# Ternary weights made on VectorE in two passes each, and the identity reloaded ahead of the inverses' transfers

## What was changed

VectorE makes both ternary weights: a compare (`is_le` the negative threshold) into a temporary, then one instruction that compares (`is_ge`) and subtracts. Three of the four passes are placed between `thresholds` and the right side of the last head, the fourth behind that right side. The semaphore `s_wt` counts to 6 instead of 8. In SyncE's program the load of the identity moves from behind the eight reads into `xinv` to ahead of them and of the wait for `s_xfree`, and the scratch `scr_x` gets two slots.

```diff
--- before.py
+++ after.py
@@ -176,7 +176,7 @@
         inv_rowsv = inv_rows.rearrange("p (g h s) -> p g h s", g=QUADS, h=2)
 
 
-        scr_x = nc.dram_tensor("scr_x", (QB, 2, PARTS, HALF // 2, HALF), F32).ap()
+        scr_x = nc.dram_tensor("scr_x", (2, QB, 2, PARTS, HALF // 2, HALF), F32).ap()
 
 
         s_const, s_x, s_gin = sem("s_const"), [sem(f"s_x_in{h}") for h in range(2)], sem("s_gin")
@@ -324,17 +324,17 @@
                     tail_loads()
 
                 sp.wait_ge(s_sub, at["sub"])
-                sp.dma_start(scr_x.rearrange("b a g c t -> (b a g) (c t)"),
+                sp.dma_start(scr_x[n.slot].rearrange("b a g c t -> (b a g) (c t)"),
                              sub_x[:].rearrange("p c t -> p (c t)")).then_inc(s_xout, 16)
                 sp.wait_ge(s_xout, at["x_out"])
+                if last >= 1:
+                    sp.dma_start(sub_x[:].rearrange("p c t -> p (c t)"), io["eye"]).then_inc(s_eye, 16)
                 sp.wait_ge(s_xfree, at["x_out"])
                 for b in range(QB):
                     for par in range(2):
                         sp.dma_start(xinv[b * HALF + par:(b + 1) * HALF:2, :, b * HALF:(b + 1) * HALF],
-                                     scr_x[b, par].rearrange("g c t -> c g t")).then_inc(s_xin, 16)
-                if last >= 1:
-                    sp.dma_start(sub_x[:].rearrange("p c t -> p (c t)"), io["eye"]).then_inc(s_eye, 16)
-                else:
+                                     scr_x[n.slot, b, par].rearrange("g c t -> c g t")).then_inc(s_xin, 16)
+                if not last:
                     sp.wait_ge(s_zlo, NK)
                     sp.dma_start(b1c, io["b1"]).then_inc(s_tl, 16)
                     sp.dma_start(b2r, io["b2"].broadcast_to([P, D])).then_inc(s_tl, 16)
@@ -405,19 +405,7 @@
             pool.wait_ge(s_sub, SUBS * NK)
             sum_squares(Step(NK - 2))
 
-            def ternary(i):
-                w = (w1, w2)[i].rearrange("p a b -> p (a b)")
-                out = (w1q.rearrange("p k f -> p (k f)"), w2q[:].rearrange("p f d -> p (f d)"))[i]
-                pool.wait_ge(s_wt, 2 + 3 * i)
-                nc.gpsimd.tensor_scalar(wtmp, w, wsum[:, 4 + i:5 + i], None, ALU.is_le).then_inc(s_wt, 1)
-                pool.wait_ge(s_wt, 3 + 3 * i)
-                nc.gpsimd.tensor_scalar(w, w, wsum[:, 2 + i:3 + i], None, ALU.is_ge).then_inc(s_wt, 1)
-                pool.wait_ge(s_wt, 4 + 3 * i)
-                nc.gpsimd.tensor_tensor(out, w, wtmp, ALU.subtract).then_inc(s_wt, 1)
-
-            ternary(0)
             sum_squares(Step(NK - 1))
-            ternary(1)
 
             def values(t):
                 pool.wait_ge(s_sr, t + 1)
@@ -756,6 +744,17 @@
                     nc.vector.tensor_tensor(sub_x[:, 0:c, s + 1:], sub_x[:, 0:c, s + 1:], sub_t[:, 0:c, 0:r],
                                             ALU.subtract).then_inc(s_sub, 1)
 
+            def compare_low(i):
+                w = (w1, w2)[i].rearrange("p a b -> p (a b)")
+                dve.wait_ge(s_wt, 2 + 2 * i)
+                nc.vector.tensor_scalar(wtmp, w, wsum[:, 4 + i:5 + i], None, ALU.is_le).then_inc(s_wt, 1)
+
+            def compare_high(i):
+                w = (w1, w2)[i].rearrange("p a b -> p (a b)")
+                out = (w1q.rearrange("p k f -> p (k f)"), w2q[:].rearrange("p f d -> p (f d)"))[i]
+                dve.wait_ge(s_wt, 3 + 2 * i)
+                nc.vector.scalar_tensor_tensor(out, w, wsum[:, 2 + i:3 + i], wtmp, ALU.is_ge, ALU.subtract).then_inc(s_wt, 1)
+
             def final_substitution(n):
 
                 substitute(n, range(HAND, 21))
@@ -912,7 +911,11 @@
             schedule(dve, period)
             final_substitution(Step(NK - 1))
             thresholds()
+            compare_low(0)
+            compare_high(0)
+            compare_low(1)
             right_side(Step(NK - 1))
+            compare_high(1)
             for r in range(REP):
                 gate_output(Step(NK - 1), r)
 
@@ -1269,7 +1272,7 @@
                 mix(t)
             transpose_rows(xq, s_xn3, s_tr2)
             pe.wait_ge(s_xl2, 4)
-            pe.wait_ge(s_wt, 8)
+            pe.wait_ge(s_wt, 6)
             for u in range(FF // P * TH):
                 h, f = u // (FF // P), u % (FF // P)
                 if u >= 4:
```

## The program it belongs to

```python
x = x + attn(layernorm(x), W_qkvz, W_ba, conv_w, dt_bias, A_log, norm_w, W_out)
x = x + xattn(layernorm(x), ctx, ctx)
x = x + ffn(layernorm(x), w1, b1, w2, b2)

# attn, per head and time step:
state = state * g_t
delta = b_t * (v_t - k_t @ state)
state = state + outer(k_t, delta)
o_t = q_t @ state
...
# ffn:
def absmean_quant(w):
    scale = mean(abs(w))
    return sign(w) * (abs(w) >= scale * 0.7)
h = gelu(x @ absmean_quant(w1).T + b1)          # w1 is 1024 x 256
out = h @ absmean_quant(w2).T + b2              # w2 is 256 x 1024
```

## The kernel as it stood

| | before |
|---|---|
| three runs | 796.23, 796.37, 797.69 us; median 796.37 |
| profiled execution: its own time | 797.85 us |
| its span | 796.0 us |
| PE / DVE / ACT / POOL busy | 719.8 / 645.7 / 506.6 / 529.1 us |
| one period of the loop, 565.90 to 604.40 us: PE / DVE / POOL busy | 37.34 / 33.86 / 30.63 us of 38.50 |
| 100 to 660 us: POOL L378 idle until the identity landed | 50.3 us, 14 times |
| 100 to 660 us: PE L1121 idle until the inverses landed | 7.2 us, 12 times |
| DMA from issue to landing: identity, `scr_x` write, `xinv` read | 3.0, 2.0, 2.2 us |
| SyncE in one period: identity issued, first and eighth `xinv` read issued | 573.10; 567.91 to 573.05 us; the identity's issue takes 0.59 us |
| substitution of one head on GpSimd: identity waited for / its `scr_x` write issued | 576.03 / 604.41 us |
| first instruction of the same substitution one head later | 614.70 us; its spread block ended at 613.80 us |
| PE L1238 idle until POOL's last sum of squares | 0.45 us |

### One profiled run, no edit

The page is one execution under the profiler, slowest core; times in us unless marked ns, Lnnn a source line. Parts: engine busy times, 40 slices in busy tenths (PEclk is TensorE's granted clock), DMA queues, the critical chain, the costliest instruction groups (busy, mean ns, idle before and its releaser), DMA issues. The chain is left out here.

```text
span 796.0 us, 16998 instructions
## 1 busy us (share of the span) xinstructions
PE 719.8 (90%) x5330; PEld 582.2 (73%) x5330; DVE 645.7 (81%) x1236; ACT 506.6 (64%) x907; POOL 529.1 (66%) x1030
## 2 busy tenths in 40 slices
PE   5977699999999999999999999999999998754788
PEld 4545367878787878787878787878787877742378
DVE  4858849989898989898989898989888898167783
ACT  3766867685858594858585867676767665213571
POOL 3504858687878787878787878778787853991100
PEclk9989899999999999999999999999999999985879
DMA  3200030303020202020202121111202027100001
GB/s 99 68 0 28 1 94 7 89 2 95 13 80 13 80 15 78 18 75 20 73 23 70 25 68 29 63 45 48 71 22 67 2 74 257 34 0 1 2 0 54
DMA packets 54258, 37.80 MB, mean 47 GB/s; under 512 B 39120, under 2 KB 43472, under 8 KB 53840
## 3 DMA queue, kind: packets, MB, share of 16 engines
q1 hardware_dynamic: 54224, 37.38, 16.3%
HBM read 32.12 MB, written 5.24 MB: 47 GB/s over the span
## 5 line engine op out<-in xcount | busy, mean ns | idle before, releaser
L782 DVE SCALAR_TENSOR_TENSOR arena<-bank,w_tap,arena 128x504 f32<-128x504 f32 (+2 forms) x384 | 254.1, 724 | 27.8 <-ACT arena L497 25.2
L378 POOL TENSOR_TENSOR sub_t<-sub_a,sub_x 128x126 f32<-128x126 f32 (+22 forms) x476 | 176.8, 371 | 95.7 <-DMA sub_x<-in_eye 50.3
L380 POOL TENSOR_TENSOR sub_x<-sub_x,sub_t 128x126 f32<-128x126 f32 (+22 forms) x476 | 186.5, 392 | 37.3
L1030 PE MATMUL bank<-x_hi,w_split 128*128 128x512 f32 x512 | 191.3, 422 | 10.1 <-DVE core L867 5.5
L1030 PEld LDWEIGHTS bank<-x_hi,w_split 128*128 128x128 f32 x512 | 98.7, 193 | 47.1 <-DVE arena L782 15.0
L1179 PE MATMUL bank<-w_out,core 128*128 128x256 f32 x512 | 122.7, 389 | 3.1 <-DVE core L867 2.2
L497 ACT ACTIVATE arena<-bank,w_tap 128x512 f32<-128x512 f32 x128 | 85.9, 686 | 43.5 <-PE bank L1030 43.5
L1179 PEld LDWEIGHTS bank<-w_out,core 128*128 128x128 f32 x512 | 97.3, 193 | 19.2 <-DVE core L867 2.4
L1030 PE MATMUL bank<-x_lo,w_split 128*128 128x512 f32 x256 | 101.9, 398 | 0.0
L1030 PE MATMUL bank<-x_hi,wz_split 128*128 128x512 f32 x256 | 93.6, 418 | 7.5 <-DVE arena L782 6.8
L396 POOL TENSOR_TENSOR sqsum<-sqsum,osq 128x1024 f32<-128x1024 f32 x32 | 76.4, 2389 | 16.5 <-DVE sub_x L756 13.5
(11 more groups left out here) (153 smaller groups left out, 1393.3 us busy)
## 6 DMA issues: line engine op xcount, KB each, us to landing
w_raw<-in_w_qkv SPq DMA_DIRECT2D x16, 512.0 KB, 4.5
w_out<-in_w_out SPq DMA_DIRECT2D x16, 257.0 KB, 4.1
wz_raw<-in_w_z SPq DMA_DIRECT2D x16, 256.0 KB, 3.0
sub_x<-in_eye SPq DMA_DIRECT2D x16, 256.0 KB, 3.0
scr_x<-sub_x SPq DMA_DIRECT2D x16, 256.0 KB, 2.0
xinv<-scr_x SPq DMA_DIRECT2D x128, 32.0 KB, 2.2
arena<-in_w SPq DMA_DIRECT2D x2, 1024.0 KB, 7.9
attn<-in_x SPq DMA_DIRECT2D x2, 512.0 KB, 4.1
```

The costliest lines, as they stand in the source:

```text
L378: nc.gpsimd.tensor_tensor(sub_t[:, 0:c, 0:r], a_col, x_row, ALU.mult).then_inc(s_sub, 1)
L380: nc.gpsimd.tensor_tensor(sub_x[:, 0:c, s + 1:], sub_x[:, 0:c, s + 1:], sub_t[:, 0:c, 0:r], ALU.subtract).then_inc(s_sub, 1)
L782: ins = nc.vector.scalar_tensor_tensor(out, pre, w_tap[n.slot][:, blk * TAPS + tap:blk * TAPS + tap + 1], out, ALU.mult, ALU.add)
L1030: ins = mm(out, split[:, a, col(kc)], x[:, kc, x_cols], start=(k == 0), stop=(k == len(terms) - 1))
```

## Forecast, written ahead of the run

The prediction took VectorE's chain of scaling and row statistics to set the end in the tail, with TensorE waiting for it. 796.4 less 7.7 (tail) less 0.7 (loop) gave 788.0 us, range 784.5 to 791.0.

## Timing with the edit

Faster: a run takes 1.0% less time than it did.

The changed kernel takes 790.11 us (median of 4 runs, 787.44 to 791.20) against 796.98 us for the kernel before in the same comparison (4 runs, 796.23 to 797.69). The medians lie 6.9 us apart. The ratio is 0.990, 95% interval 0.9884 to 0.9917, which is 6.6 to 9.2 us faster. The profiled execution took 791.20 us with a span of 789.4 us.

The account below looks back on a forecast made before the run.

Parts of the forecast that it names:

- the two stretched scale-and-add instructions would fall to 0.48 us: Tail, VectorE: without GpSimd's ternary passes over them, 3.54 and 4.67 us become 0.48 each, saving 7.25 us on the path.
- the four VectorE passes would cost nothing on the path: Tail, VectorE: passes of 2.2 us each, three within 8.35 us of idle time, the fourth within 3.91 us.
- the early identity would bring about 0.7 us: Loop: GpSimd no longer waits for the identity, but substitution also needs the spread block; 0.7 us gained in all.
- The way to the other side: Loop: identity's 256 KB delays every solve by 1.2 us in 15 periods, 18 us lost, kernel 806 us; chance of slower 0.04.
- The 0.45 us of waiting for the last sum of squares: Tail, TensorE: sums of squares no longer queue behind a ternary pass, so matmuls of L1238 lose 0.45 us of waiting.
- the sum, 8.4 us: Whole kernel: predicted gain, 7.7 us from the tail and 0.7 us from the loop, off 796.4 us.
- The idea that the order of the sums of squares, or a freer GpSimd in the loop, carried the gain: Follow-up rivals: tail gain from sums-of-squares order; or earlier identity ending GpSimd's 50.3 us loop wait. No chance given.

## Looking back

### Why the prediction was right, and which of its terms were mis-sized

The main cause of the gain is that GpSimd's ternary passes no longer overlap VectorE's scale-and-add instructions in the tail. These have two inputs in SBUF. Under a GpSimd pass that reads SBUF they took 3.54 and 4.67 us, and alone 0.45 to 0.49; the stretch from the first of these instructions to the second normalization shrank from 19.37 to 12.05 us, 7.32 us. The runs isolate this. With the weights moved and the identity left where it was the kernel took 791.19 us against 797.55. With three GpSimd passes that read SBUF, and whose result nobody uses, put back into the changed kernel it took 795.54 us, and with nine memsets of the same total length in their place 790.25 us, where the changed kernel takes 790.11. The Trainium skill has the rule on its page "SBUF — State Buffer", section "Who interferes with whom": a VectorE instruction with two SBUF inputs contends with a GpSimd instruction that reads SBUF, and not with one that only writes it. Both halves agree with the runs: 4.67 us under a reading pass, 0.45 us under memsets. The memsets were shorter pieces than the reading passes, so the length of a single pass was not held equal.

Point by point:

- That the two stretched scale-and-add instructions would fall to 0.48 us and give 7.25 us was right: 7.32 us measured.
- That the four VectorE passes would cost nothing on the path was right, for the reason given. Their sizes were off: I scaled a small three-operand instruction to 2.2 us for each pass. The compare-and-subtract takes 2.35 and 2.34 us, but the plain compare 1.28 and 1.29 us. All four together are 7.3 us and not 8.8, and they left 3.34 and 1.66 us of idle time in their two gaps.
- That the early identity would bring about 0.7 us was nearly right, and the reason held: GpSimd's wait for the most part only changed its object. Between 100 and 660 us it waited 50.3 us for the identity before, and 41.9 us for VectorE's spread block after. With this half alone the kernel took 795.71 us against 797.55, ratio 0.998 (0.996 to 1.000). That is 1.8 us by the medians, and the interval, nothing to 3.2 us, contains the 0.7 us. The largest head start shows how it is given back: the second head's inverses were written 5.4 us sooner after the first's (33.80 us behind it instead of 39.22), and the third's then came 45.47 us later instead of 40.04, because the spread block that it starts from still ended at 149.96 us (149.74 before). TensorE's pipeline, from which that block comes, had not moved: the solve beside it began at 148.82 us (148.60 before).
- The way to the other side, that the identity's 256 KB ahead of the small transfers would hold up every solve by 1.2 us, did not come about in the loop: TensorE waited 7.0 us for the inverses between 100 and 660 us instead of 7.2.
- The 0.45 us of waiting for the last sum of squares did go. It was a wait of TensorE's weight loads; the matmuls ahead of it are recorded up to 703.56 us and the next begin at 703.36, so the profile of before shows no idle time of the matmuls there, and the term was at most 0.45 us. In the profiled execution it was covered by a larger loss, for which the sum had no term. From the last solve to the first scale-and-add the changed kernel needed 23.94 us against 21.50, since TensorE's granted clock stayed at half for 10.2 us behind a pause, instead of 3.4. This is the step that missed. In the cross attention the changed kernel got 1.39 us back, at least in part from the same clock. The two together, 2.44 us lost where 0.45 was to be won, less 1.39, make up 1.5 of the 1.8 us between the sum, 8.4 us, and the 6.6 us between the two profiled spans. By the medians the gain is 6.9 us with an interval of 6.6 to 9.2, so the repeated runs do not tell 8.4 us from it.
- What brings the longer half clock stays open. The move of the weights does not: with the identity alone moved and the weights still on GpSimd it lasted 10.2 us, and with the weights alone moved 3.4 us. It was long in all four profiled kernels that load the identity ahead of the transfers, and short in both that load it behind them. With one profile of each that can be chance. If it is not, the early identity loses behind the last solve what it wins in the loop: moved alone, it made the loop 1.3 us shorter and the rest 1.3 us longer, and on top of the moved weights 2.1 us shorter and 1.9 us longer.

The idea that the order of the sums of squares, or a freer GpSimd in the loop, carried the gain falls with these runs.

### What to carry to other kernels

An instruction of VectorE with two inputs in SBUF that takes several times its usual length is to be read beside GpSimd's timeline: if a reading pass lies over it, the pass sits on the critical path although nobody waits for its result. Move such a pass into a gap of the other engine (here 7.3 us of work into 12.3 us of idle time), or let GpSimd have it while VectorE has only one input in SBUF or waits (the right side's instruction, which takes its other input from PSUM, took 0.69 us under a 5.44 us pass and 0.69 us with GpSimd idle). And before a load is moved ahead to end an engine's wait, look at when the engine's other input is ready: in the period looked at here that was 1.2 us sooner and no more.

### What the runs showed of the hardware that was not expected

- GpSimd's hold on VectorE does not last as long as its record in the profile, whose times for GpSimd are rough. Under the 5.44 us tensor_scalar pass that ended at 714.19 us, VectorE's instruction was through at 712.74, and the next of its kind ran in 0.45 us at 713.34, still under the record; with the reading passes put back the same shows (through at 706.44, the record to 707.89), and with the identity alone moved (710.46 against 711.91). That is 1.45 us each time. Under the two-input pass that ended at 718.77 us VectorE was held to 719.06.
- A plain compare over 2048 float32 elements takes 1.28 us on VectorE and 5.44 us on GpSimd. The three-operand form takes 2.35 us, so two VectorE passes (3.6 us) do what three of GpSimd did in 15.4 us.
- Memsets on GpSimd leave two-input instructions alone but delayed the one-input tensor_scalar of the normalization (2.09 us for four instead of 1.38). The Trainium skill, "SBUF — State Buffer", section "Who interferes with whom", lists tensor_scalar among the operations that can take both port pairs in a fast mode, when their operands allow it, and then contend with GpSimd; the trace agrees for this one.
- Behind a pause of 2.22 us TensorE's clock fell to half in every profile looked at, but between 0.2 and 4.9 us after the matmuls had begun again, and it stayed there for 3.4 us in two kernels and for 10.2 us in four. The 48 matmuls behind the pause took 10.7 and 11.0 us in the two, and 14.0 to 14.6 us in the four.
